# Channel means with a standing weight block, cluster order from the covariance, and the split of convolution taps moved

### What is the reference?

```python
x = conv_general_dilated(sx, w_down, (2, 2), ((1, 1), (1, 1)), feature_group_count=256)
xx = x[0].reshape(c, h * w)                     # first image alone, 256 x 4096
labels = kmeans_labels((xx - mn) / (mx - mn))   # 10 iterations and a last assignment
cl_mean = oh.T @ xx / maximum(cnt, 1.0)[:, None]
order = argsort(cl_mean.std(axis=1))            # clusters by the spread of their mean
slabel = argsort(order)[labels]
v5 = einsum('bchw,ck->bkhw', x, soh / maximum(scnt, 1.0))   # 8 means per pixel, each image
mu, var = gmm_fit(v5)                           # 10 iterations, 2 components, each image
y = sigmoid(einsum('bkn,kn->bk', box, w_conv))  # box: mu in order of var
pre_up = y[:, slabel] * x + x
x = bilinear_up_x2(repeat(pre_up, 2, axis=1) * w_up) + sx
y = relu6(w_fuse @ relu6(w_guide @ mean(x)))    # per image and channel
x = x + relu6((y - bn_mean) / sqrt(bn_var + eps) * bn_gamma + bn_beta)
```

### What does the change do?

The means are made with a standing weight block of 32 columns (8 used) and the convolution output as the moving operand, all at once at slot 0 of each image; the four strips of a round fill four groups of 32 rows in a PSUM bank, VectorE copies the bank, and eight small matmuls per image, four per round, pick the means out by pixel. The first image goes the same way, so its separate means after K-means go away. The order of the clusters comes from the Gram matrix less the outer product of the sums (the covariance), by one more round of the K-means products, not from the means of each pixel. The 12 convolution steps beside the first mixture have all nine taps on TensorE and lie in the first 12 slots. In the 96 steps, where the mixture's slot is 1, 13, 14 or 15, VectorE makes four taps and TensorE five and an addition. VectorE makes one small product of the mixture that GpSimd made.

```diff
-        perm_terms = early[:, 4096:6144].rearrange("p (c k m) -> p c k m", k=K, m=K)
-        gsum = early[:, 6144:6400]
+        gsum = early[:, 4096:4352]
+        cov = early[:, 4352:4864].rearrange("p (t c) -> p t c", t=TILES)
...
+        wide_means = prod[:, :, :].rearrange("p c f -> p (c f)")
...
+        FREE_SLOTS = 2 + EM_ITERS
         def conv_steps(n):
             if n >= 0:
                 return range(n + LEAD, min(n + LEAD, LAST - 1) + 1)
-            k = n + STEPS
+            k = min(n + STEPS, FREE_SLOTS)
             first = STEPS + KM_STEPS
-            return range(first + FREE * k // STEPS, first + FREE * (k + 1) // STEPS)
-        def split_count(step):
-            return step if step < STEPS else step - KM_STEPS
+            return range(first + FREE * k // FREE_SLOTS, first + FREE * min(k + 1, FREE_SLOTS) // FREE_SLOTS)
+        def shared(g):
+            return g < STEPS or g >= LEAD and (g - LEAD) % STEPS in (1, 13, 14, 15)
+        def shared_before(g):
+            return sum(shared(h) for h in range(g))
...
+            pool.memset(mean_w[:, :, :], 0.0)
...
-                pool.tensor_tensor(lterm[:, :, 0:K], mu2[:, :, :], ivar[:, :, :], ALU.mult)
...
-                pe.wait_ge(acc_ready, split_count(g) + 1)
+                pe.wait_ge(acc_ready, shared_before(g) + 1)
...
-            def means(bank, b, weights, strips):
-                for s in strips:
-                    for q in range(CN // P):
-                        c = s * (CN // P) + q
-                        at = strip_at(b, s) * CN + q * P
-                        for t in range(TILES):
-                            m = pe.matmul(ps[:, bank, c * K:(c + 1) * K], conv[:, t, at:at + P],
-                                          weights[:, t, :], start=t == 0, stop=t == TILES - 1)
-                return m
+            def wide_products(b, r):
+                for g in range(4):
+                    at = strip_at(b, 4 * r + g) * CN
+                    for t in range(TILES):
+                        m = pe.matmul(ps[QUAD * g:QUAD * (g + 1), PS_T + r, :], mean_w[:, t, :],
+                                      conv[:, t, at:at + CN], start=t == 0, stop=t == TILES - 1)
+                m.then_inc(wide_ps, 1)
+            def wide_pick(b, r):
+                pe.wait_ge(wide_taken, 2 * b + r + 1)
+                dst = ps[:, PS_SMALL, 0:CHUNKS * K].rearrange("p (r g q k) -> p r q g k", r=2, g=4, k=K)
+                for q in range(CN // P):
+                    m = pe.matmul(dst[:, r, q, :, :], wide_means[:, q * P:(q + 1) * P],
+                                  ident.rearrange("p (g k) -> p g k", g=4)[:, :, 0:K], start=True, stop=True)
+                m.then_inc(v_ps, 1)
...
-                for it in range(KM_ITERS + 1):
+                for it in range(KM_ITERS + 2):
+                    matrix = gram if it <= KM_ITERS else cov
                     pe.wait_ge(km_dve, 2 * it + 1)
+                    over_channels(PS_T + 1, 0, all_ones, member).then_inc(km_pe, 1)
                     for a in range(TILES):
-                        m = over_channels(PS_SMALL, K * a, lambda t: gram[:, t, a * P:(a + 1) * P], member)
+                        m = over_channels(PS_SMALL, K * a, lambda t: matrix[:, t, a * P:(a + 1) * P], member)
                     m.then_inc(km_pe, 1)
-                    over_channels(PS_T + 1, 0, all_ones, member).then_inc(km_pe, 1)
                     pe.wait_ge(km_dve, 2 * it + 2)
                     over_channels(PS_T, 0, all_ones, kt).then_inc(km_pe, 1)
-                    done = early_taps(done, 3)
-                n = 2 * (KM_ITERS + 1)
-                pe.wait_ge(km_dve, n + 1)
-                over_channels(PS_SMALL, 0, all_ones, member).then_inc(km_pe, 1)
-                pe.wait_ge(km_dve, n + 2)
-                means(PS_T + 1, 0, member_n, range(S)).then_inc(km_pe, 1)
-                for i in range(2):
-                    pe.wait_ge(km_dve, n + 3 + i)
-                    pe.matmul(ps[:, PS_SMALL, 0:K], ones[:, :], part[:, 0, 0:K], start=True, stop=True) \
-                        .then_inc(km_pe, 1)
+                    if it == 1:
+                        pe.wait_ge(km_cov, 1)
+                        pe.transpose(ps[:, PS_T + 1, P:2 * P], cov[:, 0, P:2 * P], ident).then_inc(km_low, 1)
+                    if it <= KM_ITERS:
+                        done = early_taps(done, 3)
                 early_taps(done, KM_STEPS * len(ALL_TAPS))
...
-                if k == 0 and b >= 1:
-                    pe.wait_ge(conv_done, STEPS * (b + 1))
-                    means(PS_SMALL, b, mean_w, (S - 1,)).then_inc(v_ps, 1)
...
-            def next_means(b, k):
-                if k == 2 and b == 0:
+            def image_means(b, n, between):
+                if n < 0:
                     pe.wait_ge(km_done, 1)
-                if k <= 12:
-                    pe.wait_ge(em_mix, (EM_ITERS + 1) * b + min(k, 1 + EM_ITERS))
-                else:
-                    pe.wait_ge(params, b + 1)
-                s = k // 2 - 1
-                pe.wait_ge(conv_done, STEPS * (b + 1) + 2 * s + 2)
-                means(PS_SMALL, b + 1, mean_w, (s,))
+                pe.wait_ge(conv_done, STEPS * (b + 1))
+                for r in range(2):
+                    if n >= 0:
+                        pe.wait_ge(tc[r], n + 1)
+                    wide_products(b, r)
+                between(4, 6)
+                wide_pick(b, 0)
+                between(6, 9)
+                wide_pick(b, 1)
...
+                def taps_of(lo, hi):
+                    if len(steps):
+                        conv_taps(steps[0], ALL_TAPS, lo, hi)
                 if n >= WOVEN:
-                    if len(steps):
-                        conv_taps(steps[0], ALL_TAPS, 0, 2)
+                    if fits and k == 0:
+                        image_means(b, n, taps_of)
                     widen(n)
                     if fits:
                         rest_of_mixture(b, k)
-                    if len(steps):
-                        conv_taps(steps[0], ALL_TAPS, 2, 6)
                     if iterates:
                         block_sums(EM_ITERS * b + k - 2)
-                    if len(steps):
-                        conv_taps(steps[0], ALL_TAPS, 6, 9)
-                    if iterates:
                         mixture_sums(EM_ITERS * b + k - 2)
-                else:
-                    alone = n >= 0
-                    if len(steps):
-                        conv_taps(steps[0], ALL_TAPS if alone else PE_TAPS, 0, 4)
-                    if iterates:
-                        block_sums(EM_ITERS * b + k - 2)
-                    if len(steps):
-                        conv_taps(steps[0], ALL_TAPS if alone else PE_TAPS, 4, 6 if alone else 5)
-                    if iterates:
-                        mixture_sums(EM_ITERS * b + k - 2)
-                    if fits:
-                        rest_of_mixture(b, k)
+                    continue
+                if len(steps) and n >= 0 and shared(steps[0]):
+                    conv_taps(steps[0], PE_TAPS, 0, len(PE_TAPS))
+                    rest_of_mixture(b, k)
+                    widen(n)
+                    add_dve_taps(steps[0])
+                    continue
+                if fits and k == 0:
+                    taps_of(0, 4)
+                    image_means(b, n, taps_of)
                     if n >= 0:
                         widen(n)
-                    if len(steps) and alone:
-                        conv_taps(steps[0], ALL_TAPS, 6, len(ALL_TAPS))
-                    elif len(steps):
-                        add_dve_taps(steps[0])
-                    for g in steps[1:]:
-                        conv_taps(g, PE_TAPS, 0, 5)
-                        add_dve_taps(g)
-                if fits and k >= 2 and k % 2 == 0 and b + 1 < B:
-                    next_means(b, k)
+                    continue
+                more = 6 if n >= 0 else 5
+                taps_of(0, 4)
+                if iterates:
+                    block_sums(EM_ITERS * b + k - 2)
+                taps_of(4, more)
+                if iterates:
+                    mixture_sums(EM_ITERS * b + k - 2)
+                if fits:
+                    rest_of_mixture(b, k)
+                if n >= 0:
+                    widen(n)
+                taps_of(more, 9)
+                for g in steps[1:]:
+                    conv_taps(g, ALL_TAPS, 0, 9)
...
+                for a in range(TILES):
+                    raw = cov[:, a, a * P:2 * P]
+                    dve.scalar_tensor_tensor(raw, ps[:, PS_GRAM + 2, a * P:2 * P], lean[:, 2, a:a + 1], raw,
+                                             ALU.mult, ALU.add)
+                dve.drain().then_inc(km_cov, 1)
...
-                n = 3 * (KM_ITERS + 1)
-                dve.wait_ge(km_pe, n + 1)
-                tsc(cnt[:, 0, :], ps[:, PS_SMALL, 0:K], 1.0, None, ALU.max)
-                recip(cnt[:, 1, :], cnt[:, 0, :])
```

(155 more changed lines are left out.)

2 lines of the change are left out of this document (removed).

### Where does the old version spend its time?

How to read it: one execution, slowest core, us unless ns; L and a number is a source line. 1 busy time by engine, 2 the same in 40 slices (tenths; PEclk the granted TensorE clock), 3 DMA queues, 4 the chain that set the end, 5 groups by cost and what they waited for, 6 DMA issues and landing times.

```text
span 2279.6 us, 30127 instructions
## 1 busy us (share of the span) xinstructions
PE 2025.4 (89%) x9813; PEld 1132.5 (50%) x9813; DVE 1370.0 (60%) x3216; ACT 1336.8 (59%) x1712; POOL 318.8 (14%) x489
## 2 busy tenths in 40 slices
PE   7979767999999999999999999999999999666654
PEld 2334633455555555555555555555555555555543
DVE  6874366666645665466636664566546663887743
ACT  6652133466666666766666666666667666434653
POOL 0000000011111111111111111111111111222220
PEclk9998677799999999999999999999999999777987
DMA  6642243489999999999999999999999999988999
GB/s 241 251 192 111 113 168 126 180 331 401 396 412 425 412 397 407 416 419 403 395 412 423 409 396 411 425 414 396 407 418 421 399 400 377 399 318 320 424 427 392
DMA packets 119066, 808.37 MB, mean 355 GB/s; under 512 B 11904, under 2 KB 20096, under 8 KB 28800
## 3 DMA queue, kind: packets, MB, share of 16 engines
q1 hardware_dynamic: 84096, 538.02, 58.7%
q10 hardware_dynamic: 34816, 268.44, 28.5%
HBM read 537.99 MB, written 268.44 MB: 354 GB/s over the span
## 4 chain that ended last, share of the span: by engine, by line
PE 64%; DVE 14%; issue 8%; DMA 8%; DVEq 4%; ACT 1%; ACTq 0%; POOLq 0%; SPq 0%; POOL 0%
PE ps L572 31%; PE ps L750 17%; PE ps L592 5%; DVE xres L1175 5%; DMA out<-xres 3%; PE ps L697 3%; PE ps L738 3%; DVEq L1180 2%; DMA xin<-x 2%; DMA out<-xin 2%; DVE prod L831 1%; DVE odds L844 1%; PE ps L704 1%; PE ps L641 1%; PE ps L610 1%
## 5 line engine op out<-in xcount | busy, mean ns | idle before, releaser
L572 PE MATMUL ps<-xin,taps 128*64 128x504 f32 (+1 forms) x4160 | 1033.3, 635 | 19.9 <-DVEq L333 11.9
L1175 DVE SCALAR_TENSOR_TENSOR xres<-ps,scale,xres 128x1024 f32<-128x1024 f32 x464 | 584.3, 1281 | 202.5 <-PE ps L750 141.3
L750 PE MATMUL ps<-interp,pairs 128*128 128x256 f32 x2048 | 518.4, 410 | 95.0 <-DVE xres L1175 38.6
L572 PEld LDWEIGHTS ps<-xin,taps 128*64 128x64 f32 x4160 | 281.0, 138 | 547.2 <-issue 544.7
L454 ACT ACTIVATE junk<-xin 128x2048 bf16<-128x2048 f32 x256 | 487.9, 1906 | 21.2 <-ACTq L486 9.8
L750 PEld LDWEIGHTS ps<-interp,pairs 128*128 128x128 f32 x2048 | 410.6, 206 | 172.3 <-issue 100.0
L523 ACT ACTIVATE xres<-xres,shift 128x2048 f32<-128x2048 f32 x232 | 452.7, 1996 | 40.0 <-DMA xres<-x 32.5
L465 ACT ACTIVATE conv<-ps 128x512 f32<-128x512 f32 x128 | 76.5, 598 | 430.9 <-PE ps L572 381.1
L413 POOL TENSOR_TENSOR interp<-cst 128x1024 f32<-128x1024 f32 x128 | 243.2, 1919 | 522.8 <-PE ps L750 516.1
L513 ACT ACTIVATE pairs<-ps 128x512 f32<-128x512 f32 x256 | 138.7, 593 | 117.1 <-PE ps L738 83.1
L399 POOL TENSOR_TENSOR coef<-mu,ivar 128x16 f32<-128x16 f32 x80 | 17.8, 223 | 1320.5 <-DVEq L849 1320.5
(11 more groups left out here) (188 smaller groups left out, 1205.1 us busy)
## 6 DMA issues: line engine op xcount, KB each, us to landing
xin<-x ACTq DMA_DIRECT2D x128, 2048.0 KB, 14.0
xres<-x SPq DMA_DIRECT2D x200, 1024.0 KB, 14.5
out<-xres SPq DMA_DIRECT2D x200, 1024.0 KB, 6.5
xres<-x SPq DMA_DIRECT2D x32, 960.0 KB, 12.7
out<-xres SPq DMA_DIRECT2D x32, 960.0 KB, 9.2
xin<-x SPq DMA_DIRECT2D x24, 1024.0 KB, 12.7
out<-xin SPq DMA_DIRECT2D x24, 1024.0 KB, 15.3
xres<-x SPq DMA_DIRECT2D x32, 64.0 KB, 13.5
```

The costliest lines, as they stand in the source:

```text
L572: mm = pe.matmul(dst[:, :, 1:] if kx == 0 else dst, taps[:, 2 * t + i, ALL_TAPS.index((ky, kx)), :], tap_input(t, i, ky, kx), start=n == 0 ...
L750: mm = pe.matmul(ps[:, PS_UP + m // 2, (m % 2) * 2 * W:(m % 2 + 1) * 2 * W], pairs[:, m, :], interp[:, 2 * m:2 * m + 2, :].rearrange("c r ...
L1175: m = dve.scalar_tensor_tensor(dst, up[:, at], scale[:, b % 2, 2 * t + i:2 * t + i + 1], dst, ALU.mult, ALU.add)
```

### How fast was the old version?

| measure | value |
|---|---|
| median of 3 runs | 2282.49 us (2275.53 to 2283.76) |
| the profiled execution, its own time | 2281.37 us |
| its span in the profile | 2279.6 us |
| busy: TensorE, VectorE, ScalarE, GpSimd | 2025.4, 1370.0, 1336.8, 318.8 us |
| moved by DMA | 808.37 MB, 354 GB/s over the span |
| chain that ended last | TensorE 64%, VectorE 14%, issue 8%, DMA 8% |

### Faster or slower?

New time over old: 1.044, so slower.

The kernel after takes 2381.1 us (median of 4 runs, 2375.61 to 2386.97) against 2281.84 us (4 runs, 2275.53 to 2283.76): a ratio of 1.044 with a 95% interval of [1.0407, 1.0474], so it is slower by 4.4%. The profiled execution spans 2373.8 us.

The account below looks back on a forecast made before the run. TensorE was taken to set the pace of the main steps, with DMA as full, allowing about 5%. Main steps 40, start 20, first mixture 5, last two images -5 sum to 60 us: 2222 us, between 2165 and 2275.

Parts of the forecast that it names:

- TensorE sets the pace, so less work on it shortens the step: Main steps: TensorE, busy 391.73 of 400 us, sets the step; with DMA as full, lighter TensorE work brings at most about 5%.
- VectorE's four taps cost TensorE a wait of 2 us in three slots and save 3 in four: Slots 1, 13, 14, 15: a shared step saves 3 us, about 2 return as waits in 1, 13, 14; 6 us gained per image.
- The means save 7 us of TensorE per image, and slot 0 loses 3: New means take 8 plus 2 us against 17, saving about 7 us per image; standing in one piece at slot 0 loses 3.
- Limited by DMA: Main steps: some 10 us an image over six images, limited by DMA, give 40 us after rounding down for stalls.
- The start: 20 us gained, and 0 to 10 in the first mixture: First image's new means and K-means round gain 20 us; first mixture with nine TensorE taps stays about equal or gains 10.
- The last two images lose 5 us: Last two images: they lose some 5 us to the means at slot 0.
- the 40 us: Main steps: the gain forecast over six images, some 10 us each, limited by DMA and rounded down for stalls.

### Why was the prediction wrong?

A slot is a step's place among the 16 of its image; the main steps are the 96 that convolve, upsample and store; the mixture iterates in slots 2 to 11. The main cause of the 4.4%: the change made TensorE wait for VectorE, at two places, and after these waits the granted clock fell, so that the matmuls themselves took longer. In the main steps TensorE's idle time grew by 153.0 us (29.4 to 182.4), while its busy time, with less work, fell by only 13.3 us at a granted clock of 0.92 instead of 1.00. First, a small product of the mixture's constant was moved from GpSimd to VectorE, where it stands in the chain that TensorE waits for in every iteration: with the constant alone made as before the kernel took 2306.14 us instead of 2381.1, and in a kernel without VectorE's taps in the main steps that gave 2226.29 instead of 2315.35 us. Second, VectorE's four taps in slots 1, 13, 14 and 15: with them taken out alone it took 2315.35 us. With both costs undone it took 2226.29 us, 2.4% faster than before the change.

- **TensorE sets the pace, so less work on it shortens the step.** This step failed. TensorE was busy 98% of the main steps before, but directly behind it stood VectorE's chain: the rest of the last output, the large product and sum of the mixture, the normalisation. The old means, at the end of every second step, had run while that chain went on. Without them TensorE waited in every mixture slot instead of every second one. Even with both costs undone the main steps took 1475.1 us against 1478.2, with slots 2 to 11 at 15.39 for 15.81 us. TensorE was busy 40.7 us less there, and 37.5 us of that came back as idle time: the waits for VectorE's chain grew from 21.9 to 43.1 us and those for the input's landing from 3.7 to 23.2 us. (The step of 16.4 us from which the prediction started was misread as well: 1478.2 us over 96 steps are 15.4, which changes nothing in the sum.)
- **The moved product was not priced at all.** The prediction left it out of the sum. As time on VectorE it is 0.18 us and a gap, 80 times, some 20 us. An equal product that no one reads, added to the kernel with both costs undone and nothing else of the constant moved, took the time from 2226.29 to 2315.78 us: TensorE's wait grew from 0.72 to 1.10 us per iteration, the clock of the main steps went from 0.99 to 0.94, and a mixture slot from 15.39 to 16.84 us.
- **VectorE's four taps cost TensorE a wait of 2 us in three slots and save 3 in four.** The wait was foreseen, but not its size nor the fall of the clock behind it, and so the term has the wrong sign. The wait was 88.9 us in 18 slots, or 4.9 us each (6.2, 5.4 and 3.2 us in slots 1, 13 and 14). The taps begin, as the prediction said, after the work that follows TensorE's five; but beside GpSimd's interpolation single taps took 2.22 to 2.39 instead of 0.75 us, so that the eight operations in slots 1 and 13 took some 8.5 us and not 6, and the granted clock of slots 1, 13, 14 and 15 was 0.86 to 0.91 on average. A gain of 6 us per image was forecast; taking the taps out gained 66 us (in the profiled executions 53.3 us in the main steps, or 9 per image). Slot 15, where TensorE did not wait for the sum, did gain: 11.91 for 13.24 us without the taps.
- **The means save 7 us of TensorE per image, and slot 0 loses 3.** The new means were cheaper than forecast, 29.4/8 + 17.3/8 = 5.8 us per image instead of 10. But slot 0 went from 14.87 to 20.06 us (19.07 with both costs undone) where 3 us were forecast: the wide products and the small matmuls that pick the means out lie there in one piece, and only the last strip of the old means, 119.0/56 = 2.1 us, left it. In the one looked at TensorE was busy for all of its 18.70 us at the full clock, so there it is TensorE's own work, not a hold on what stands behind, that makes it longer.
- **Limited by DMA.** The kernel after did not come to that: 367 GB/s in the main steps against 404. With both costs undone it was 403 GB/s, and there the taps waited 23.2 us for their input (3.7 before), 17.0 of it in slot 13 (18.72 for 15.78 us), which follows a short slot. Whether the DMA engines would have let the main steps become much shorter than this is not shown.
- **The start: 20 us gained, and 0 to 10 in the first mixture.** Right in direction and too small: 53.5 us. The first mixture's first product began 11 us earlier (277.7 for 288.9 us), from the first to the tenth iteration 99 instead of 124 us passed, and the remaining 17 us came before the first main step, where no convolution steps were left. With nine taps on TensorE the clock was 0.91 instead of 0.70 in the stretch from 290 to 420 us.
- **The last two images lose 5 us:** 8.0 us, but 1.2 with both costs undone and the new means in place, so the means are not the larger part of it.

That 2226.29 us, without the two costs, lies at the forecast of 2222 is chance: the start gave twice what was forecast and the main steps next to nothing of the 40 us.

The clock is the part that no term of the sum had. The profile before shows a clock of 1.00 through 1,478 us with waits of 0.8 us in every second slot, and it says nothing of how far it was from falling. The Trainium skill, page "TensorE: Matmul & The Clock Gate", Part 1, section "What's actually happening", says that the clock is gated by how busy TensorE has lately been and that the lower level is half of the higher; the 3.61 us for eight tap records right after a wait of 1.06 us, against 2.02 us for the same eight after one of 0.27 us, are 1.8 times as long, which agrees if most of them ran at the lower level. What exactly the chip asks for was not measured here. Open as well: the old means together with the constant as before was not run, so the worth of moving the means to slot 0 is known only with the clock already low (20 us to the old means' favour with the taps kept).

### What carries over to other kernels?

When an engine is busy 98% of the time, look which engine ends the next wait behind it and by how much: here 40.7 us less work came back as 37.5 us of waits, and work that looked like cost had filled waits (unread products of 58.6 us in its place made a kernel 31 us faster). Price every operation that is moved into the chain which TensorE waits for, however small, and read the granted clock beside the wait: here a product of 0.18 us and its gap took the clock to 0.90 in 46 of the 60 mixture slots of the main steps, where it had been 0.90 in one and 1.00 in the rest. Before giving VectorE extra work, look what must come first and whether GpSimd works beside it: the four taps gained 1.3 us in the slot where TensorE did not wait for them, and cost 4.8 us in slot 1, where they came late and met GpSimd's product.

### What did the runs show of the hardware that was not expected?

With a wait of 1.10 us on average in each mixture slot the granted clock was 0.90 in 48 of the 60 slots, with 1.6 us more for the same matmuls in the slots compared, while with 0.72 us on average it was 1.00 in 59. A two-input operation of VectorE on 512 elements took 0.75 us alone; of 41 that overlapped with GpSimd's product 24 took 2.22 to 2.39 us and 17 still 0.74 to 0.76. GpSimd's product took 1.90 us alone and 1.94 to 2.34 us, 2.22 on average, when it met VectorE's taps. The wide products, 32 columns of weights and 512 moving columns in four groups of output rows, kept TensorE busy 29.4 us for 256 records, 0.115 us each, although one lasted 0.597 us.
